# Tables made between the columns of a dense group, and one load for the bounds of finished nodes, in a graph network kernel

**Profiler page.** The page is one execution under the profiler, slowest core; times in us unless marked ns, Lnnn a source line. Parts: engine busy times, 40 slices in busy tenths (PEclk is TensorE's granted clock), DMA queues, the critical chain, the costliest instruction groups (busy, mean ns, idle before and its releaser), DMA issues. The chain is left out here.

```text
span 9302.5 us, 178267 instructions
## 1 busy us (share of the span) xinstructions
PE 7322.9 (79%) x56432; PEld 5977.1 (64%) x56433; DVE 4425.5 (48%) x5729; ACT 2397.5 (26%) x3942; POOL 5795.6 (62%) x5901
## 2 busy tenths in 40 slices
PE   2777778776888887888857888888886888887885
PEld 2656656655777776888846666666665666666663
DVE  4655555553111212111126665656664666665665
ACT  2545545452000000000012222222223222222223
POOL 2444444443777756777727777777764777777773
PEclk9988888888888888989968898989897988998897
DMA  4444434435666666666742222222222222222222
GB/s 115 155 153 147 160 141 153 154 141 183 232 230 245 236 206 232 249 249 241 259 108 63 72 68 69 72 69 71 69 67 64 72 69 72 69 68 69 72 72 57
DMA packets 562586, 1230.78 MB, mean 132 GB/s; under 512 B 311863, under 2 KB 391838, under 8 KB 533328
## 3 DMA queue, kind: packets, MB, share of 16 engines
q1 hardware_dynamic: 362120, 748.77, 23.3%
q0 software_dynamic: 187232, 233.06, 12.2%
q10 hardware_dynamic: 13160, 248.05, 6.6%
HBM read 948.01 MB, written 281.42 MB: 132 GB/s over the span
## 5 line engine op out<-in xcount | busy, mean ns | idle before, releaser
L842 POOL DMA_INDIRECT data<-h_parts,idx x2508 | 2595.2, 1035 | 2070.2 <-issue 1039.1
L1726 POOL DMA_INDIRECT data<-q_rows,idx x3328 | 3151.6, 947 | 1156.3 <-issue 1001.9
L963 PE MATMUL p_z<-hs,adj 128*128 128x192 bf16 x22638 | 2275.9, 262 | 290.6 <-DMA adj<-counted 157.1
L963 PEld LDWEIGHTS p_z<-hs,adj 128*128 128x128 bf16 x22638 | 2078.8, 105 | 595.2 <-issue 402.1
L1058 ACT CAST adj<-p_count 128x1012 bf16<-128x1012 f32 x836 | 911.3, 1100 | 605.9 <-PE p_count L952 597.8
L1928 DVE TENSOR_TENSOR_SCAN run<-reset,run,p_turn 128x1024 f32<-128x1024 bf16 x416 | 974.2, 2342 | 151.7 <-PE p_turn L1793 147.1
L1858 ACT COPY back<-p_back 128x1024 f32<-128x1024 f32 x418 | 423.2, 1012 | 2413.0 <-PE p_back L1746 2413.0
L555 DVE TENSOR_TENSOR hot<-p_ramp,ends 128x2048 f32<-128x2048 f32 x416 | 949.7, 2283 | 0.5 <-issue 0.4
L1752 PE MATMUL part<-hot,t 128*128 128x128 f32 x6688 | 913.1, 296 | 45.2 <-issue 45.2
L1752 PEld LDWEIGHTS part<-hot,t 128*128 128x128 f32 x6688 | 882.0, 213 | 45.7 <-issue 45.7
L1757 PE MATMUL part<-hot,back 128*128 128x128 f32 x6688 | 815.1, 275 | 0.0
(11 more groups left out here) (300 smaller groups left out, 6724.4 us busy)
## 6 DMA issues: line engine op xcount, KB each, us to landing
adj<-counted SPq DMA_DIRECT2D x152, 3136.0 KB
counted<-adj ACTq DMA_DIRECT2D x76, 3136.0 KB
reset<-flags SPq DMA_DIRECT2D x208, 512.0 KB
data<-q_rows,idx POOLq DMA_INDIRECT x3328
data<-h_parts,idx POOLq DMA_INDIRECT x2508
feat<-in_ea_blocks SPq DMA_DIRECT2D x208, 128.0 KB
ea<-in_ea_cols SPq DMA_DIRECT2D x154, 88.0 KB
rden<-node_rows SPq DMA_DIRECT2D x50, 256.0 KB
```

The costliest lines, as they stand in the source:

```text
L842: pool.indirect_dma_start(out=data[:, p, j, 0:PARTS], out_offset=None, in_=table[:, :], in_offset=bass.IndirectOffsetOnAxis(ap=idx[:, p, j ...
L963: mm = pe.matmul(p_z[:, 0:PARTS], adj[:, (q + 1) % 2, hi, :], hs[:, hi, :], start=(hi == 0), stop=(hi == BLOCKS - 1))
L1726: pool.indirect_dma_start(out=data[:, r, j, :], out_offset=None, in_=q_rows[:, :], in_offset=bass.IndirectOffsetOnAxis(ap=idx[:, r, j:j + ...
```

**Starting point.**

| | value |
|---|---|
| time before, median of 3 runs | 9293.24 us (9290.43 to 9294.93) |
| profiled execution, its own time | 9304.37 us |
| span in the profile | 9302.5 us |
| TensorE matmul busy (PE) | 7322.9 us, 79% |
| VectorE busy (DVE) | 4425.5 us, 48% |
| ScalarE busy (ACT) | 2397.5 us, 26% |
| GpSimd busy (POOL) | 5795.6 us, 62% |
| mean granted TensorE clock | 0.873 |
| DVE busy, 800 to 1500 us (first convolution) | 405.47 us of 700 |
| PE busy, 800 to 1500 us | 548.86 us of 700 |

**Reference program.**

```python
def conv(h, W, b):
    m = jnp.concatenate([h[dst], h[src], edge_attr], axis=1) @ W + b
    return jax.ops.segment_sum(m, dst, num_segments=n_nodes)
h = jax.nn.relu(conv(x, W1, b1))
h = jax.nn.relu(conv(h, W2, b2))
return conv(h, W3, b3)
...
x = _layernorm(x + _L0_gnn_ref(x, edge_attr_16, edge_index, ...))
x = _layernorm(x + _L1_gnn_ref(x, edge_index, edge_attr_16, ...))
```

**Modification.** In the first convolution, the table of the next group and that of the group after it are made inside the dense group: the splits of the edge attributes behind the columns 3 and 7, the comparisons behind the columns 4 and 8. Ahead of the loop only the first table is made, not two. The two bounds of the finished blocks are packed into one integer (high times 32 plus low), so one load with a mask and a shift replaces two loads; in the convolutions TensorE and VectorE load it ahead of the scatter and its addition, and VectorE loads the place of the group's sums there too.

```diff
+            def pack(to, first_nodes, n, turns):
+                v.memset(bounds[:, n, 0:2], 0)
+                v.memset(bounds[:, n, turns + 1:turns + 2], QUADS)
+                then(v.tensor_scalar(bounds[:, n, 2:turns + 1], first_nodes, 9, None, ALU.arith_shift_right))
+                then(v.scalar_tensor_tensor(out=to[:, :], in0=bounds[:, n, 1:turns + 2], scalar=float(QUAD_BASE),
+                                            in1=bounds[:, n, 0:turns + 1], op0=ALU.mult, op1=ALU.add))
...
-def finished_quads(chip, eng, k, body, ready=None, table=None):
-
-    table = chip.quads if table is None else table
-    bound = lambda at: eng.value_load(table[0:1, bass.ds(at, 1)], min_val=0, max_val=QUADS)
-    low, high = bound(k + 1), bound(k + 2)
+def quads_of(eng, table, k):
+
+    both = eng.value_load(table[0:1, bass.ds(k + 1, 1)], min_val=0, max_val=(QUAD_BASE + 1) * QUADS)
+    low = eng.snap((both & (QUAD_BASE - 1)).with_bounds(min_val=0, max_val=QUADS))
+    return low, eng.snap((both >> 5).with_bounds(min_val=0, max_val=QUADS))
+
+
+def finished_quads(eng, bounds, body, ready=None):
+    low, high = bounds
     with eng.If(high > low):
...
                         by_window(k, pos, POS_P.index(pos))
+                        if pos == POS_P[-1]:
+                            finished = quads_of(pe, chip.quads, k - 1)
                         for q in done_with(pos):
                             scatter(k, q, k * H + (nth[pos] + 1))
...
                             turn(k, pos)
-                            finished_quads(chip, pe, k - 1, convolve, banks_read)
+                            finished_quads(pe, finished, convolve, banks_read)
...
+            def table_free(k, n):
+                v.wait_ge(s_part, k * H + (H + n - 1))
+
...
-            for n in (0, 1):
+            for n in range(1 if first else 2):
                 prepare_hot(0, n, False)
...
+                        if pos == POS_P[-1]:
+                            begin = begin_of(k, pos)
+                            finished = quads_of(v, chip.quads, k - 1)
                         for q in done_with(pos):
                             finish_dense(k, q, k * H + (nth[pos] + 1))
                         if pos == POS_P[-1]:
-                            finish(k, pos)
-                            nodes(k)
-                        prepare_hot(k, nth[pos] + 2)
+                            finish(k, pos, begin)
+                            nodes(finished)
+                        if not first:
+                            prepare_hot(k, nth[pos] + 2)
                     else:
                         q = POS_E.index(pos)
                         if first:
-                            prepare_hot(k, nth[pos] + 2)
                             for i in range(2, GC):
                                 pair(k, q, i)
                                 if i == 2 and pos - 1 in POS_P:
                                     finish(k, pos - 1)
+                                if i in (3, 7):
+                                    table_free(k, nth[pos] + (1 if i == 3 else 2))
+                                    split_ea(k, nth[pos] + (1 if i == 3 else 2))
+                                if i in (4, 8):
+                                    build_hot(k, nth[pos] + (1 if i == 4 else 2)).then_inc(s_hot, 1)
                                 if i == 5:
                                     finish(k, pos)
                                     place_slots(k, q)
...
-            finished_quads(chip, eng, k - 1, body, ready, chip.nodes)
+            finished_quads(eng, quads_of(eng, chip.nodes, k - 1), body, ready)
```

More of the change, by code:

```diff
@@ L39 @@
 QUADS = NP // P // QUAD
+QUAD_BASE = 32
+assert QUADS < QUAD_BASE
 HB = QUADS * QUAD
@@ L240, in prepare @@
         pna_ends = sb("pna_ends", [P, NG + 1, 2 * G], I16)
-        pna_quads = sb("pna_quads", [1, TURNS + 2], I32)
+        pna_quads = sb("pna_quads", [1, TURNS + 1], I32)
+        bounds = sb("bounds", [1, 2, TURNS + 2], I32)
         pna_regs = sb("pna_regs", [1, 3, NG + 1], I32)
@@ L453, in _ @@
             then(v.tensor_scalar(chip.slots[:, 1:], chip.slots[:, 1:], slot_w[:, 0:1], None, ALU.add))
[L455 to L458, removed]
+            def pack(to, first_nodes, n, turns):
[4 more added lines that the diff above has]
+                                            in1=bounds[:, n, 0:turns + 1], op0=ALU.mult, op1=ALU.add))
+            pack(chip.quads, base[:, TURN::TURN], 0, KT)
             v.wait_ge(s_counts, 64)
@@ L496, in _ @@
             then(v.tensor_scalar(span[:, 1, :], span[:, 0, :], 7, None, ALU.arith_shift_right))
-            v.memset(pna_quads[:, 0:2], 0)
-            v.tensor_scalar(pna_quads[:, 2:TURNS + 1], rows[:, 0, SLOTS::SLOTS], 9, None, ALU.arith_shift_right)
-            v.memset(pna_quads[:, TURNS + 1:], QUADS)
+            pack(pna_quads, rows[:, 0, SLOTS::SLOTS], 1, TURNS)
             v.memset(wf[:, 0, 0:1], 1.0)
@@ L820, in _ @@
                     if pos == POS_P[-1]:
-                        finished_quads(chip, sp, k - 1, store)
-            finished_quads(chip, sp, KT - 1, store)
+                        finished_quads(sp, quads_of(sp, chip.quads, k - 1), store)
+            finished_quads(sp, quads_of(sp, chip.quads, KT - 1), store)
             sp.wait_ge(s_out, 32 + 16 * QUADS)
@@ L1036, in _ @@
             gate(pe)
-            finished_quads(chip, pe, KT - 1, convolve)
+            finished_quads(pe, quads_of(pe, chip.quads, KT - 1), convolve)
         @block.scalar
@@ L1110, in summed @@
                     act.wait_ge(s_dense_added, k * NQ + 2)
-                finished_quads(chip, act, k - 1, stage, summed)
+                finished_quads(act, quads_of(act, chip.quads, k - 1), stage, summed)
             further_windows_of(act, further)
@@ L1171, in split_ea @@
                 split_in_three(ea[:, b], to, s_ea_step, k * (4 * TURN) + 4 * n)
+            def table_free(k, n):
+                v.wait_ge(s_part, k * H + (H + n - 1))
             def prepare_hot(k, n, begun=True):
                 if begun:
-                    v.wait_ge(s_part, k * H + (H + n - 1))
+                    table_free(k, n)
                 if first:
@@ L1183, in window, with begin_of, finish @@
                 return bass.ds(at, P)
-            def finish(k, pos):
+            def begin_of(k, pos):
+                return v.value_load(chip.cregs[0:1, BASE, bass.ds(k * TURN + (pos + 1), 1)], min_val=0, max_val=N)
+            def finish(k, pos, base=None):
                 n = nth[pos]
-                base = v.value_load(chip.cregs[0:1, BASE, bass.ds(k * TURN + (pos + 1), 1)], min_val=0, max_val=N)
+                base = begin_of(k, pos) if base is None else base
                 rows, at = (slice(0, M), M) if pos in POS_P else (slice(D, KC), EA)
@@ L1311, in rows, with nodes @@
                 v.tensor_tensor(part(2), conv[:, :, :], part(1), ALU.subtract).then_inc(s_h, 1)
-            def nodes(k):
-                finished_quads(chip, v, k - 1, rows)
+            def nodes(finished):
+                finished_quads(v, finished, rows)
                 v.memset(scratch[:, 1:2], 0.0).then_inc(s_nodes, 1)
@@ L1372, in _ @@
             finish_dense(KT, 0, KT * H + 1)
-            nodes(KT)
+            nodes(quads_of(v, chip.quads, KT - 1))
 def pipeline(eng, *stages):
@@ L2130, in __init__ @@
         self.ends = held("kept_ends", [P, NG + 1, 2 * G], I16)
-        self.quads = held("kept_quads", [1, TURNS + 2], I32)
+        self.quads = held("kept_quads", [1, TURNS + 1], I32)
         self.regs = held("kept_regs", [1, 3, NG + 1], I32)
@@ L2174, in gnn @@
             chip.rare = sb("rare", [1, 3], I32)
-            chip.quads = sb("quads", [1, KT + 2], I32)
+            chip.quads = sb("quads", [1, KT + 1], I32)
             prepare(chip, x_pad, src_cols, dst_pad, dst_cols, heads, col_ends, col_heads, firsts, slot_heads, flags,
@@ L2185, in gnn @@
         chip.ends = sb("ends", [P, NG + 1, 2 * G], I16)
-        chip.nodes = sb("nodes", [1, TURNS + 2], I32)
+        chip.nodes = sb("nodes", [1, TURNS + 1], I32)
         chip.regs = sb("regs", [1, 3, NG + 1], I32)
```

**Estimate beforehand.** TensorE was taken to set the pace in the first convolution, waiting there for VectorE's tables. Gains of 145 (259 - 114), 40, 15 and 5 us sum to 205 us, so 9293 becomes about 9088 us, range 8995 to 9180.

**Effect.** New time over old: 0.950, so faster.

The changed kernel takes 8830.02 us (8826.79 to 8830.95, 4 runs), the kernel before 9294.08 us (9290.43 to 9296.61, 4 runs): a ratio of 0.950 with a 95% interval of 0.9484 to 0.9517. It is 464 us faster; the predicted range was 8995 to 9180 us. The profiled execution after took 8826.79 us with a span of 8825.0 us.

The account below looks back on a forecast made before the run.

Parts of the forecast that it names:

- The direction: Whole kernel: faster by 205 us, with chances of 0.86 for faster, 0.07 for within 0.2% and 0.07 for slower.
- The waits that the tables cost: Before each dense group's third column, first convolution: TensorE waits for two tables, 69 waits of 3.75 us, 259 us.
- The new waits that the pieces between the columns would cause: Dense groups, first convolution: two high_hot buffers absorb most of each piece; 1.5 us per group remain, 114 us in 76.
- The single load, asked earlier, in the first convolution: Around the finished nodes: about half of TensorE's 55.5 and 34.0 us in issue should go, 40 us.
- The later stages: Later convolutions: 15 us gained from 43.4 us of issue waits at 28 places; stages behind: 5 us.
- The way to slower: Dense groups, first convolution: no piece absorbed, 6.0 us lost per group instead of 3.75, about 9430 us; slower had 0.07.

**Why the prediction was wrong.**

The direction was right: 205 us of gain were forecast, 464 us came. The main cause of the gain is that TensorE no longer waits for VectorE ahead of each dense group's third column: those waits fell from 315.9 to 41.7 us, and with the long pauses gone the granted clock in the first convolution rose from 0.88 to 0.95, which took another 100.5 us off the same matmuls. With the new places of the tables alone the kernel took 8956.4 us (the kernel before, run beside it, 9284.2 us), so they carry 328 us; with the single load alone it took 9161.3 us, so that carries 123 us.

- **The waits that the tables cost (forecast 259 us): too small by the part not looked at.** The view began at 300 us of the span. Over the whole first convolution, which begins at 151 us, the waits are 315.9 us, and 296.5 us without the one of 19.4 us at the start.
- **The new waits that the pieces between the columns would cause (forecast 1.5 us a group, 114 us): the step that failed first.** The changed kernel's waits for `high_hot`, start left out, are 25.8 us, 0.34 us a group. I had seen that a piece of 1.4 to 1.6 us is longer than the 0.57 us that VectorE idles in a column, and that two buffers help, but the 1.5 us came from no row. As an estimate from the rows, two steps of 1.2 us less the 0.5 us of a `high_hot` leave VectorE 1.9 us: each piece fits, and a whole table of 3.0 us is 1.1 us too long. With each table made in one piece between the columns the waits grew from 41.7 to 139.1 us, 0.85 us each, and the time to 8919.8 us.
- **The clock: a term left out of the sum.** The forecast counted idle time only. In the kernel before, a pause of TensorE from 1005.6 to 1008.5 us, at the loads of the bounds, was followed by 3.5 us at a clock of 0.58, and the next wait for `high_hot`, of 2.3 us, by 4.1 us at 0.58. The mean of 0.873 stood in the profile, but I did not ask what stood ahead of the slow stretches. With pauses of 3.1 us put back on TensorE at 52 places, and VectorE's work left alone, the clock fell to 0.92 and the busy time rose by 63.1 us. The Trainium skill, on the page "TensorE: Matmul & The Clock Gate", section "Why this matters for your kernels", says that long idle gaps between bursts of matmuls send the array back to its lower clock; the trace agrees at these pauses, though not at each, and the first two are shorter than the gaps that the page warns of.
- **The single load, asked earlier, in the first convolution (forecast 40 us): right in kind.** TensorE's waits in issue around the finished nodes fell from 93.0 to 6.0 us, and 35.3 us came back as waits for VectorE's additions, so 51.7 us were gained, besides the clock: with the single load alone matmul busy time fell by 31.6 us.
- **The later stages (forecast 15 + 5 us): 42.2 and 16.0 us by the spans of the profiled runs.** These are the second and third convolution, and the stages behind. The second gave 38.2 us of the 42.2 us, the third 4.0 us; in the third, waits for gathered rows that rose from 13.9 to 30.3 us took most of the gain back. Of the issue waits, 43.4 us before without the start of the passes, 12.1 us are left (54.5 us less one of 42.4 us).
- **The way to slower (nothing of the pieces absorbed, 6.0 us lost in each group, about 9430 us) did not occur**: 0.34 us a group were lost.

So the forecast of 9088 us was 258 us too high. Of this, about 100 us are the clock in the first convolution, 88 us the new waits that did not come (114 - 25.8), 37 us the part of the old waits outside the view (296.5 - 259), and about 50 us the loads (11.7 us in the first convolution, 38.2 us behind it). These come from the profiled runs, whose difference is 13 us larger than that of the medians, and add up to some 276 us.

**What to carry to other kernels.**

Where a profile shows one engine waiting on one long piece of another's work, and that other engine is only half busy, move the work behind steps that have a buffer of slack, and cut it: here the move was worth about 240 us and the cut about 90 us more. How long a piece may be is estimated from the step's period, the helper's own time in it and the number of buffers (here, with steps of 1.2 us and two buffers, pieces of 1.4 to 1.6 us cost 0.34 us a group, and pieces of 3.0 us cost 0.85 us at each wait). When long pauses of TensorE go, count the clock as well: read the granted clock of the stretch and look at what follows each pause, and sum waits over the whole stage, not over a part of it. Two loads of a register and a branch on them stood as a pause of 2.3 to 2.9 us on TensorE at each turn, so ask early and ask once; the two were not tried apart.

**What the runs showed of the hardware.**

The clock does not follow the sum of the idle time alone; how that time is cut up counts too. In the first convolution ("loads alone" is the single load with the tables left ahead of the third column, "pause put back" is the change with four idle loads of a register, "tables alone" is the new places with the two loads):

| kernel | TensorE idle us | matmul busy us | granted clock |
|---|---|---|---|
| before | 454.7 | 1573.0 | 0.88 |
| loads alone | 406.8 | 1541.4 | 0.90 |
| pause put back | 306.9 | 1535.6 | 0.92 |
| tables in one piece | 229.0 | 1483.3 | 0.94 |
| tables alone | 190.2 | 1512.6 | 0.92 |
| the change | 138.0 | 1472.5 | 0.95 |

The kernel with the tables in one piece idles 38.8 us more than that with the tables alone, yet its matmuls are 29.3 us shorter: its waits are of about 0.85 us, while the other keeps 37 pauses of 2.3 to 2.9 us around the finished nodes. And a pause is no sure sign: one of 3.1 us was followed by half clock, a later one of the same length by full clock. What decides between the two was not tried. In the kernel before, by windows, the same is seen:

```profile
1005.60:1008.50 2.90, 0.04 (x2) 0.04 (x2) 0.29 (x1) 0.00 (x0) 1.99 (x4) 1.00 1.00 415
1008.50:1012.00 3.50, 3.50 (x27) 2.44 (x28) 3.11 (x7) 1.25 (x3) 2.89 (x3) 0.58 0.95 358
1012.00:1015.30 3.30, 1.00 (x9) 0.76 (x8) 3.20 (x7) 0.96 (x1) 2.69 (x3) 0.93 0.54 144
1015.30:1019.40 4.10, 4.09 (x24) 3.01 (x24) 1.28 (x3) 2.47 (x2) 3.19 (x4) 0.58 0.18 36
...
1034.80:1037.50 2.70, 0.06 (x1) 0.00 (x0) 2.67 (x5) 0.84 (x1) 2.09 (x3) 1.00 0.79 312
1037.50:1042.00 4.50, 4.46 (x41) 3.27 (x42) 2.75 (x7) 3.28 (x3) 3.28 (x5) 1.00 0.54 166
```

Behind the first pause the clock fell to 0.58, and again behind the wait of 2.3 us that ended at 1015.3 us; behind the last one, of 2.7 us, it stayed at 1.00.

Long pauses are not the only thing that goes with a fall. By the clock records of the traces, TensorE stood at its lower level for 491.5 us in 82 stretches of the first convolution before, and for 150.2 us in 22 stretches after. Of these 22, 21 begin 1 to 5 us behind the start of the matmuls on finished nodes, which come at 23 places; the waits just ahead are of at most about 1.1 us. One such place in the changed kernel, by windows:

```profile
658.00:664.00 6.00, 4.19 (x36) 3.25 (x34) 2.68 (x5) 1.92 (x5) 3.03 (x4) 0.96 0.84 343
664.00:672.00 8.00, 8.00 (x47) 6.48 (x46) 2.78 (x8) 2.39 (x5) 6.05 (x7) 0.50 0.58 200
```

Whether the short waits or the matmuls there bring this about was not tried.

The time of a register load goes with one transfer. By the instruction records, the two loads of the bounds on TensorE took 0.89 to 0.94 us each in the first convolution before (74 loads), the single load of the change 0.30 to 0.32 us (37 loads), and the four idle loads 0.71 to 0.98 us at 52 groups and 0.29 to 0.32 us at the other 24. ScalarE's store of the counts (3136 KB) kept the DMA engines busy during every one of the slow loads, and hardly or not at all during the fast ones; during some of the fast ones other transfers kept them as busy. The store is issued at the end of a dense group. In the kernel before, it stood 1.7 us ahead of the first load of the bounds:

```profile
1003.14 0.34 ACTq L1067 DMA_DIRECT2D counted<-adj  x1
```

So asking earlier also took the load out of the time of this store. No run moved the store by itself, so it is not shown that the store causes the difference. The Trainium skill gives about 600 ns as the floor of a `tensor_load` ("DMA: Bandwidth & Descriptors", section "Latency and other measured facts"); the loads of 0.30 us lie below it.
